# Fewer first gathers, later waits in the second product, and a new order at both ends of an attention and mixture-of-experts kernel

## The diff under test

- `AHEAD = 8`: POOL gathers 8 tiles first instead of 15; after the scatters of slot n it gathers the tiles 8 ahead of slot n's own.
- `expert_down` no longer waits for all units of a slot at its head; before each unit's first matmul it waits for that unit.
- `y_out` of the last slot makes gate·b2 ahead of the wait for PE, and then one operation from the bank (bank·gate + that) instead of two.
- The DMAs of `bo` and `bs2` go behind POOL's constants and `rsqrt(0)`; DVE normalizes the rows ahead of `c_turned(0)`.
- Wo's four parts go to steps 1 to 4 (from 1, 4, 5, 6), and W2's pieces of steps 2 and 3 to steps 5 and 6.
- The last key (step 31's) is made in step 30 instead of 29, and its `kh` behind step 29's `pT`.

```diff
-        W2_AT = [{0: 0, 1: 0, 4: 0, 5: 0, 6: 0, 12: 2, ...
+        W2_AT = [{0: 0, 1: 0, 2: 0, 3: 0, 4: 0, 12: 2, ...
+        AHEAD = 8
...
-                pool.dma_start(bo_bc[:, :], ...)
-                pool.dma_start(bs2_bc[:, :], ...)
...
                 rsqrt(0)
+                pool.dma_start(bo_bc[:, :], ...)
+                pool.dma_start(bs2_bc[:, :], ...)
...
-                    if n in (1, 4, 5, 6):        # POOL and ACT
+                    if n in (1, 2, 3, 4):
...
-                for q in range(XU):
+                for q in range(AHEAD):
                     gather(q)
...
-                    for q in range(XU, NBLK):
-                        if SLOT_OF[q - XU] == n - 1:
-                            gather(q)
+                    for q in range(TILE0[n] + AHEAD, min(TILE0[n + 1] + AHEAD, NBLK)):
+                        gather(q)
...
+                normalize(x_tile, "ln1", 0, lambda t: xrows[:, t, 0:C])
                 c_turned(0)
-                normalize(x_tile, "ln1", 0, lambda t: xrows[:, t, 0:C])
...
-                    if 1 <= p < PAIRS - 1 and n + 1 < N:
+                    if 1 <= p < PAIRS - 1 and n + 1 < N - 1:
                         k_out(n + 1)
...
                     if n:
                         pt_out(n - 1)
+                    if n + 1 == N - 1:
+                        k_out(n + 1)
...
+                    if n == NS - 1:
+                        for q in range(TILE0[n], TILE0[n + 1]):
+                            dve.wait_ge(s["yw_s"], q - 1)
+                            nc.vector.tensor_scalar(yb[:, q % 2, :], b2_e, gate(q), None, ALU.mult).then_inc(s["yadd"], 1)
+                            dve.wait_ge(s["added"], 16 * TILE0[SLOT_OF[q - YW] + 1])
+                            dve.wait_ge(s["yadd"], q + 1)
+                            dve.wait_ge(s[("g2", "g2w")[q - TILE0[n]]], (n + 1, 2 + SEQ[n][1])[q - TILE0[n]])
+                            nc.vector.scalar_tensor_tensor(out=yw[:, q % YW, :], in0=bank_y[q % 3][:, 0:C], scalar=gate(q),
+                                                           in1=yb[:, q % 2, :], op0=ALU.mult, op1=ALU.add).then_inc(s["yw_s"], 1)
+                        return
...
-                    if p < PAIRS - 2 and not (g and p == 0):
+                    if n + 2 == N - 1:
+                        query(n + 2)
+                    elif n + 1 == N - 1:
+                        key(n + 1)
+                    elif p < PAIRS - 2 and not (g and p == 0):
                         qk(n + 2)
...
                 def expert_down(n):
-                    pe.wait_ge(s["hh_lo_s"], UNIT0[n + 1])
                     if wide:
                         ...
                             for f in range(NF):
+                                if t == 0 and f % 2 == 0:
+                                    pe.wait_ge(s["hh_lo_s"], UNIT0[n] + f // 2 + 1)
...
                     else:
                         for f in range(NF):
+                            if f % 4 == 0:
+                                pe.wait_ge(s["hh_lo_s"], UNIT0[n] + f // 4 + 1)
```

More of the change, by code:

```diff
@@ L145, in xattn_moe_kernel @@
         NPIECES = NE * NF * C // CW
-        W2_AT = [{0: 0, 1: 0, 4: 0, 5: 0, 6: 0, 12: 2, 20: 2, 26: 2}.get(n, 0 if n > 27 else 2 if n % PAIRS in (0, 7) else 1) for n in range(N)]
+        W2_AT = [{0: 0, 1: 0, 2: 0, 3: 0, 4: 0, 12: 2, 20: 2, 26: 2}.get(n, 0 if n > 27 else 2 if n % PAIRS in (0, 7) else 1) for n in range(N)]
         assert sum(W2_AT) == NPIECES
@@ L451, in _ @@
             def _(pool):
-                pool.dma_start(bo_bc[:, :], bo.rearrange("(a n) -> a n", a=1).broadcast_to([P, C])).then_inc(s["bo_in"], 16)
-                pool.dma_start(bs2_bc[:, :], bs2.rearrange("(a n) -> a n", a=1).broadcast_to([P, C])).then_inc(s["bs2_in"], 16)
                 def rsqrt(stat):
@@ L515, in _ @@
                 rsqrt(0)
+                pool.dma_start(bo_bc[:, :], bo.rearrange("(a n) -> a n", a=1).broadcast_to([P, C])).then_inc(s["bo_in"], 16)
+                pool.dma_start(bs2_bc[:, :], bs2.rearrange("(a n) -> a n", a=1).broadcast_to([P, C])).then_inc(s["bs2_in"], 16)
                 for i in (2, 3):
@@ L542, in _ @@
                             piece_lo(i)
-                    if n in (1, 4, 5, 6):
-                        c = (1, 4, 5, 6).index(n)
+                    if n in (1, 2, 3, 4):
+                        c = (1, 2, 3, 4).index(n)
                         piece_lo(8, slice(2 * c, 2 * c + 2))
@@ L1010, in y_out @@
                     e = expert(dve, n)
+                    gate = lambda q: xs[:, q % XU, bass.ds(e + (C + 1), 1)]
+                    b2_e = b2_bc[:, bass.ds(e, 1), :].rearrange("p a c -> p (a c)")
+                    if n == NS - 1:
[5 more added lines that the diff above has]
+                            dve.wait_ge(s[("g2", "g2w")[q - TILE0[n]]], (n + 1, 2 + SEQ[n][1])[q - TILE0[n]])
+                            nc.vector.scalar_tensor_tensor(out=yw[:, q % YW, :], in0=bank_y[q % 3][:, 0:C], scalar=gate(q), in1=yb[:, q % 2, :],
+                                                           op0=ALU.mult, op1=ALU.add).then_inc(s["yw_s"], 1)
+                        return
                     for q in range(TILE0[n], TILE0[n + 1]):
@@ L1016, in y_out @@
                             dve.wait_ge(s["g2w"], 2 + SEQ[n][1])
-                        nc.vector.tensor_tensor(yb[:, q % 2, :], bank_y[q % 3][:, 0:C], b2_bc[:, bass.ds(e, 1), :].rearrange("p a c -> p (a c)"),
-                                                ALU.add).then_inc(s["yadd"], 1)
+                        nc.vector.tensor_tensor(yb[:, q % 2, :], bank_y[q % 3][:, 0:C], b2_e, ALU.add).then_inc(s["yadd"], 1)
                         if q >= YW:
@@ L1021, in y_out @@
                         dve.wait_ge(s["yadd"], q + 1)
-                        nc.vector.tensor_scalar(yw[:, q % YW, :], yb[:, q % 2, :], xs[:, q % XU, bass.ds(e + (C + 1), 1)], None,
-                                                ALU.mult).then_inc(s["yw_s"], 1)
+                        nc.vector.tensor_scalar(yw[:, q % YW, :], yb[:, q % 2, :], gate(q), None, ALU.mult).then_inc(s["yw_s"], 1)
                 dve.wait_ge(s["ebready"], 1)
```

## The computation

```python
x = x + attention(layernorm(x), ctx, ctx, mask)   # 16 heads of 64; 120 keys a batch row; softmax
h = layernorm(x)
probs = softmax(h @ Wg); vals, idx = top_k(probs, 2)      # 8 experts
w = vals / (sum(vals) + 1e-9)
out = sum over the 2 chosen e of w_e * (silu(h @ W1[e] + b1[e]) @ W2[e] + b2[e])
out = out + 0.1 * (silu(h @ Ws1 + bs1) @ Ws2 + bs2)       # shared expert
x = x + out
```

## Baseline

| | |
|---|---|
| median of 3 runs | 635.07 us (635.04 to 635.55) |
| profiled execution | 631.55 us |
| its span | 629.5 us |
| PE busy | 604.8 us, 96% of the span |
| ACT, DVE, POOL busy | 372.5, 360.9, 324.8 us |
| mean granted TensorE clock | 0.997 |

### One profiled run, no edit

The page is one execution under the profiler, slowest core; times in us unless marked ns, Lnnn a source line. Parts: engine busy times, 40 slices in busy tenths (PEclk is TensorE's granted clock), DMA queues, the critical chain, the costliest instruction groups (busy, mean ns, idle before and its releaser), DMA issues.

```text
span 629.5 us, 13319 instructions
## 1 busy us (share of the span) xinstructions
PE 604.8 (96%) x4711; PEld 536.4 (85%) x4711; DVE 360.9 (57%) x740; ACT 372.5 (59%) x1036; POOL 324.8 (52%) x347
## 2 busy tenths in 40 slices
PE   6999999999999999899999899999999999999995
PEld 5776797779776886687988789999999999999995
DVE  4676626762686446765897343755555646564632
ACT  4779508671678339747346264948484848484650
POOL 4976517874579439647251700137425653564443
PEclk9999999999999999999999989999999999999999
DMA  8521262356335444300424538996979997989441
GB/s 267 161 68 35 85 168 87 112 169 175 102 118 169 135 166 146 90 1 0 139 73 151 159 116 285 340 308 185 315 209 339 234 347 190 358 221 311 99 102 20
DMA packets 57582, 106.35 MB, mean 169 GB/s; under 512 B 8173, under 2 KB 30734, under 8 KB 55598
## 3 DMA queue, kind: packets, MB, share of 16 engines
q1 hardware_dynamic: 42094, 63.44, 31.8%
q10 hardware_dynamic: 7840, 32.30, 14.0%
q0 software_dynamic: 7584, 9.76, 8.2%
HBM read 80.24 MB, written 26.16 MB: 169 GB/s over the span
## 4 chain that ended last, share of the span: by engine, by line
PE 70%; ACT 11%; DVE 7%; POOL 5%; issue 4%; another core or an unknown queue 2%; POOLq 0%; ACTq 0%; DVEq 0%
ACT pr L1094 7%; PE bank_s L304 4%; PE bank_s L1584 4%; PE bank_t L306 4%; PE bank_t L305 4%; PE bank_t L304 4%; PE bank_s L306 4%; PE bank_s L305 4%; PE bank_q L304 4%; PE bank_m L304 4%; PE bank_q L306 4%; PE bank_q L305 3%; PE bank_m L305 3%; PE bank_m L306 3%; PE bank_k L305 3%
## 5 line engine op out<-in xcount | busy, mean ns | idle before, releaser
L1094 ACT ACTIVATE pr<-bank_s,nmax 128x120 f32<-128x120 f32 x256 | 88.5, 372 | 42.6 <-DVE nmax L674 42.2
L490 POOL TENSOR_TENSOR pr<-pr,rsum 128x480 f32<-128x480 f32 x64 | 62.8, 988 | 60.7 <-DVE rsum L678 60.2
L1006 DVE TENSOR_TENSOR hh_lo<-hbT,hh_hi 128x512 fp32r<-128x512 f32 x78 | 53.9, 692 | 67.1 <-ACT hh_hi L1224 55.7
L597 POOL TENSOR_TENSOR nop<-nop 128x1 f32<-128x1 f32 x39 | 21.6, 553 | 124.2 <-issue 62.7
L1221 ACT ACTIVATE hbT<-bank_s,b_col 128x256 f32<-128x256 f32 (+1 forms) x120 | 42.6, 421 | 67.1 <-issue 26.3
L598 POOL DMA_INDIRECT out_dram<-yw,xs x39 | 66.3, 1700 | 10.4 <-POOL nop L597 8.8
L575 POOL DMA_INDIRECT xs<-rows_d,sorted_i x39 | 43.2, 1107 | 45.2 <-issue 26.5
L1094 ACT ACTIVATION_READ_ACCUMULATOR pr<-bank_s,nmax 128x1 f32 x256 | 55.6, 217 | 0.0
L1224 ACT ACTIVATE hh_hi<-hbT 128x512 fp32r<-128x512 f32 x78 | 49.3, 632 | 2.5
L1073 ACT ACTIVATE qh<-bank_q,bias_t 128x512 f32<-128x512 f32 x32 | 22.6, 706 | 42.5 <-PE bank_q L306 42.5
L1182 ACT ACTIVATE xg<-bank_s,bias_t 128x512 f32<-128x512 f32 x32 | 22.0, 688 | 38.5 <-PE bank_s L306 22.9
(11 more groups left out here) (367 smaller groups left out, 2153.4 us busy)
## 6 DMA issues: line engine op xcount, KB each, us to landing
praw<-in_L_ffn_W SPq DMA_DIRECT2D x32, 256.0 KB, 2.9
w2s<-zg_hi SPq DMA_DIRECT2D x32, 256.0 KB, 3.6
w2s<-zg_lo SPq DMA_DIRECT2D x32, 256.0 KB, 3.9
aT_hi<-w2s SPq DMA_DIRECT2D x32, 256.0 KB
aT_lo<-w2s SPq DMA_DIRECT2D x32, 256.0 KB
w2n_hi<-w2s ACTq DMA_DIRECT2D x6, 1024.0 KB
w2n_lo<-w2s ACTq DMA_DIRECT2D x6, 1024.0 KB
wq_raw<-in_L_ffn_W ACTq DMA_DIRECT2D x5, 1024.0 KB
```

The costliest lines, as they stand in the source:

```text
L490: nc.gpsimd.tensor_tensor(pt, pt, rsum[:, n % 2, h, :].rearrange("p (t a) -> p t a", a=1).broadcast_to([P, GT, SK]), ALU.mult).then_inc(s[ ...
L1006: nc.vector.tensor_tensor(hh_lo[:, n % 2, u, :], hbT[:, i % 4, :], hh_hi[:, n % 2, u, :].bitcast(F32), ALU.subtract).then_inc(s["hh_lo_s"], 1)
L1094: last = nc.scalar.activation(pr[:, n % 2, h, t, :], bank_s[h][:, t * SK:(t + 1) * SK], ACT.Exp, bias=nmax[st], accum_out=ssum[st])
```

## On the chip

New time over old: 0.9929, so faster.

Twenty runs of the changed kernel have a median of 632.32 us (625.55 to 641.42), twenty of the kernel before 635.11 us (634.40 to 636.12). The ratio is 0.9929, 95% interval 0.9914 to 0.9944, so 0.7% less. The ratio leaves out executions more than 1.5% above the fastest of their kernel; of the changed kernel these are 7 of 20, so the ratio flatters a kernel whose times scatter by 16 us where the others' scatter by 2, and I give the median of all beside it: 0.4% less. The forecast of 630.8 (−4.25 us) lies beside −4.5 by the ratio and −2.8 by the medians. The scatter is itself a result, and the experiments come back to it.

What follows compares the result with a forecast made beforehand. PE, busy 604.8 of 629.5 us, was taken as the bound. Gains of 0.65, 0.65, 0.7, 5.45 and 1.9 (−9.35) plus 5.1 for a late gather gave −4.25, so 630.8 us from 635.07; range 625.0 to 637.0.

Steps and rivals of the forecast that it cites:

- The first gathers: Shared expert: the 15 gathers hold ACT's silu and so PE; with 8 the idling and clock loss go, gain 5.45 us.
- as chance of the execution: Profiled execution of the kernel before, 631.55 us: its 3.5 us below the median of 635.07 was taken as chance.
- semaphore traffic: Shared expert: gathers falling one behind another were read as holding ACT's silu through their semaphores; part of the 5.45 us.
- The late gathers: Expert stage, slot 4: tile 8's gather, behind slot 0's scatters, makes PE wait 3.4 us plus 1.7 of clock, loss 5.1.
- PE's sequencer runs ahead: Second product: the 55 added unit waits were priced at 0; 1 to 3 us in all if that cover failed.
- the last sign that the prediction gave for being wrong: Whole kernel: PE's idle time moves to places priced at nothing, above all POOL's scatters, which now stand behind gathers.
- the rival's 4.7: Second late wait, at the turning at 479.34, up to 4.7 us; part of "Gathers late in two places", chance 0.12.
- that rival's 11.5: Gathers late in two places, priced at slots 4 and 7: 11.5 us lost in all, 637.2 us, chance 0.12.
- The beginning: Kernel start: rows made 0.85 us sooner, PE's first weights no longer behind two DMAs; gain 0.65 us.
- The lower bound I gave: Kernel start: a gain of −0.5 us, if the clock comes up later under an earlier first product.
- Wo's pieces and the key: Wo: one split leaves ACT's step, gain 0.65 us; step 30: the last key's matmuls fill PE's idle hole, gain 0.7.
- The end: Last slot: PE restarts 1.3 us sooner, and one `y_out` operation in place of two gains 0.57; together 1.9 us.

Runs made afterwards that it cites:

- first15: The changed kernel with the gathers alone put back as before (15 first, later ones 15 ahead): 632.81 us, ratio 0.9958.
- split8_7: The changed kernel with 8 first gathers, the other 7 at slot 0's first four units, later ones 15 ahead: 624.85 us, ratio 0.9849.
- seven_at_silu: As split8_7, but the seven later gathers start behind the shared expert's 25th silu: 623.63 us, ratio 0.9885.
- fifteen_at_silu: As seven_at_silu, but all 15 first gathers in one row behind the 25th silu: 630.20 us, ratio 0.9994.
- start_only: The kernel before with the beginning alone changed (two DMAs behind `rsqrt(0)`, `normalize` ahead of `c_turned(0)`): 629.81 us, ratio 0.9991.
- tail_only: The kernel before with the new `expert_down` unit waits and last `y_out` alone: 628.61 us, ratio 0.9969.
- wo_key_only: The kernel before with Wo's and W2's pieces and the last key alone moved: 629.14 us, ratio 0.9969.
- changed_again: The changed kernel itself, timed once more in the third group: 633.87 us, ratio 1.0038 to the kernel before.
- third group: The last group of runs, on chip 1, with wo_key_only, fifteen_at_silu, before_scatters and changed_again; the kernel before had a median of 630.17 us there.
- before_scatters: The changed kernel with POOL gathering the tiles 8 ahead just before a slot's scatters, not behind them: 642.91 us, ratio 1.0193.

## Afterwards

### Why the prediction was right, and where it was not

**The first gathers: right in the holder, too small in size for that chip, open in the how.** Predicted 5.45 us, found 5.53 against the profile of before, and the wait of 3.4 went with the clock's dip. The two agree because both are read from that one profile. By the medians of first15 and split8_7 the row costs 8.0 us on the first chip, and first15's profile has a pause of 6.6 us and not 3.4. The prediction took the 3.5 us between profile and median "as chance of the execution"; none of 43 executions came near the profiled one, and a dearer pause in them would explain it, but no profile of such an execution was taken. That the row of gathers is what does it was a reading of "remote" and of a coincidence in time; split8_7, seven_at_silu and fifteen_at_silu bear it out, with one correction: it is the length of the row. 8, and 7 behind a gap of 5 us, do nothing to PE, 11 cost it 0.60 us of idling, and 15 cost 2.9 to 6.6 us in the five profiles that have the row early (before, first15, start_only, tail_only, wo_key_only). That it is "semaphore traffic" is not shown. A price that varies so would also make the kernel before differ from chip to chip by 5 us, but no profile of it on the later chip was taken, so this is argued and not shown.

**The late gathers: right in kind and in the first place, too small in sum.** Slot 4 was named, and its tile was 9.0 us under way, where I took 10.2 by the scatters; the wait was 2.19 us, where I took 3.4. By the rule of the Trainium skill's "DMA: Bandwidth & Descriptors", section "Anatomy of one DMA — SWDGE (gpsimd) path", the estimate was 2.3 us, and no wait would have come. Here the trace disagrees: this tile, issued behind two scatters under full engines, took 9.0 us, four times that estimate. The term of the sum was 3.4 + 1.7 = 5.1 for one late gather. Measured were 9.5 us in the profiled execution, for three reasons. There are four late gathers, not one, and only some of their places are the same from run to run. Behind those with a wide slot's second product behind them PE idles another 1.2 us, which I had priced at nothing because "PE's sequencer runs ahead": ahead it is not when it has just waited for a gather. And the clock, which I charged at 1.7, cost nothing in one execution and some 3.5 to 4.5 us in two others; this is one source of the 16 us of scatter. By the last sign that the prediction gave for being wrong, idle time at places priced at nothing, it failed here in part: slots 10, 11 and 20 have 0.75 + 1.21 + 2.80 + 0.63 = 5.4 of the 8.8 us. The better measure is the difference of split8_7 from the changed kernel, which is the price of the late gathers alone: 632.3 − 624.85 = 7.5 us. The two were not timed in one group, but the kernel before took 635.1 and 635.0 us beside them. On the other chip changed_again and seven_at_silu differ by 10.2 us, with the kernel before at 630.2 and 630.6.

**Wrong labels.** I called the turning at 479.34 slot 7's. It is slot 10's, the first whose tiles are gathered behind slot 5's drain. The scatter at 477.22 is slot 6's, and what ended POOL's idling at 485.67 was DVE's `yw` and not a landing, so the 8.45 us are an upper bound and not a time to landing. A late gather did come at slot 10, but with 0.75 + 1.21 us and not the rival's 4.7. The loss of the whole stage, 9.5 us, lies all the same nearer to that rival's 11.5 than to the forecast's 5.1, and in the third group the kernel did end slower.

**The beginning: wrong.** Predicted 0.65 us, found 0.02. The step that failed is the overlap behind "they could start 0.85 us sooner": they did start sooner (7.29 in place of 8.44), but so did PE's dummy matmuls, which then ran out against the context's transfer; PE worked at little more than half its later pace to 10 us and lost it again. The lower bound I gave comes near to this, but it named the clock, and the granted clock in the profile is 1.00 there.

**Wo's pieces and the key.** 0.66 at the key for 0.7 predicted; about 0.5 at Wo for 0.65, since of the two idle times only the first had ACT's split behind it, and a little more beside it from a `kh` wait that went. Together 1.36 by the trace for 1.35.

**The end.** Predicted 1.3 + 0.57 = 1.9; PE and DVE gained 2.06, and 1.54 came out. The step that failed is that nothing was priced behind DVE: POOL's chain of scatters takes 0.5 us back.

**The sum** was near by luck in part. The terms without late gathers came to −9.35, and split8_7 measured −10.1 on that chip; but inside this the first gathers were 5.45 by the prediction and 8.0 by the runs, and the rest 3.9 and 2.15. The late gathers took 5.1 by the prediction and 7.5 by the runs. So three terms are off by 1.8 to 2.6 us each and leave 1.5 us between −4.25 and the −2.8 of the medians. And the number of before on which all rest holds for the first chip alone.

### What to carry to other kernels

In this kernel the best was to gather early, but in two batches: 8 tiles at once (11 cost little more) and the rest when POOL has nothing to do (seven_at_silu, ratio 0.9885 to the kernel before; split8_7, 0.9849), rather than fewer tiles and each one just in time. A prefetch distance is to be counted in the landing time under the load of that stage, here 9 us for a tile, and not in tiles; and what is put on a queue of read-add-write transfers that wait for each other lengthens every slot. A kernel whose waits depend on when transfers land is judged on several chips and by its scatter, not by one ratio.

### What the runs showed of the hardware that I had not expected

- A row of 15 indirect gathers, issued 1.25 us apart, pauses PE by 2.9 to 6.6 us in its last third and up to 2.3 us behind it, wherever the row lies (359 to 365 us, or 373 to 378 when it starts some 16 us later); a row of 11 costs 0.60 us, and a gap of 4.7 us behind the eighth removes the pause.
- The same binary of the kernel before had medians of 635.0 us on one chip and of 630.6 and 630.2 us in two groups on another.
- After 1.10 us of idling at 4.5 us PE's dummy matmuls ran at 228 ns each (3.19 us for 14) and not 136 (1.91). All ten profiles with the earlier start have such a hole and 2.86 to 3.19 us for the 14, and all four without it 1.85 to 1.97. No run has the earlier start without the hole.
- PE's two register reads cost about 1.2 us when they stand behind a wait (five of five), and nothing that shows when PE has not just waited.
- A read-add-write scatter of a tile had landed 11.5 us after its issue with the DMA engines 100% busy, and 4.8 us after it (491.45 to 496.20 in before_scatters) at 69%; a gather behind two scatters took 9.0.
